# Half-height score and maxima products in a decoder layer: scores and maxima in 64-row tiles, value products by key tile

## The diff under test

- Scores: four products of 64-row halves (57 rows used: a row of ones that carries the maxima, and three planes of 8 rows of each of two head groups), 200 columns each, in place of two of 109 rows and 400 columns.
- Maxima: units of a 64-row half in place of 128 rows, in another order; the last tile (the 4 queries left of each 32) still has all rows. A unit is issued inside the score step, and the score products start with the half that the unit before left free.
- The maxima are transposed by VectorE, and GpSimd subtracts them from the query rows before these are laid out; the TensorE fill `M0` goes.
- Values: eight products a key tile instead of four a step, with four `pr` buffers instead of two.
- Query and key planes go through DRAM, to be laid out by heads; batch 2's context is loaded and normed in the prologue, and the constant rows of `ks` are set there by VectorE.
- TensorE's program is unrolled over all batches.

```diff
-                rows = qbd[s][:, :, :].rearrange("p h q -> p (h q)")[:, P * rt:P * rt + w]
-                nc.tensor.matmul(mxp[unit_slot(s, unit)][0:w, 0:CHW[c]], rows, khi[s][:, CHO[c]:CHO[c] + CHW[c]],
-                                 start=True, stop=True).then_inc(mx_filled, 1)
...
+                    r = tile // QT32
+                    free_half[0] = 1 - r // 2
+                    half = slice(64 * (r // 2), 64 * (r // 2) + 64)
+                    rows = qbd[s][half, tile % QT32, r % 2, :, :].rearrange("p j i -> p (j i)")
+                    nc.tensor.matmul(dst, rows, khi[s][half, keys], start=True, stop=True).then_inc(mx_filled, 1)
...
-                for g in range(2):
-                    group = 2 * h + g
-                    last = nc.tensor.matmul(score[h][0:w, g, :], ks[s][:, group, P * kt:P * kt + w],
-                                            qs[s][:, GW * group:GW * group + GW], start=True, stop=True)
+                for i in range(2):
+                    r = 2 * h + i
+                    for g in (free_half[0], 1 - free_half[0]):
+                        rows = slice(64 * g, 64 * g + 32 + PARTS)
+                        last = nc.tensor.matmul(score[h][:, g, 2 * N * i:2 * N * i + 2 * N],
+                                                ks[s][rows, r, P * kt:P * kt + P],
+                                                qs[s][rows, r, :, :].rearrange("p a q -> p (a q)"), start=True, stop=True)
+                among()
                 last.then_inc(scored, 1)
...
-                pe.wait_ge(exp_done, STEPS * n + u + 1)
-                for c in range(HG):
-                    place = kt * H + 2 * (HG * h + c)
-                    last = nc.tensor.matmul(
-                        pvp[32 * c:32 * c + 2 * VW, 2 * N * h:2 * N * (h + 1)],
-                        vs[s][:, place:place + 2, :].rearrange("p g i -> p (g i)"), pr[h][:, :, c, :],
+                pe.wait_ge(exp_done, STEPS * n + 2 * kt + 2)
+                for h in range(2):
+                    for c in range(HG):
+                        place = kt * H + 2 * (HG * h + c)
+                        last = nc.tensor.matmul(
+                            pvp[32 * c:32 * c + 2 * VW, 2 * N * h:2 * N * (h + 1)],
+                            vs[s][:, place:place + 2, :].rearrange("p g i -> p (g i)"), pr[(2 * kt + h) % 4][:, :, c, :],
...
+                            nc.vector.reduce_max(mx[:, :, 0], mxs[s][:, :, :], AXL.X)
+                            dve.drain()
+                            wait_past(dve, max_taken, n)
+                            nc.vector.transpose(mrow[:, :, :].rearrange("p t i -> p (t i)"),
+                                                mx[:, :, :].rearrange("p t i -> p (t i)")).then_inc(max_done, 1)
...
+                nc.gpsimd.tensor_tensor(qless[:, :, 0:full], src[:, :, 0:full],
+                                        rows[:, 0:HG * full].rearrange("p (g i) -> p g i", g=HG),
+                                        ALU.subtract).then_inc(max_taken, 1)
+                pool.drain()
+                shape = [P, HG, 2, N]
+                nc.gpsimd.tensor_tensor(qs[s][:, :, :, :], qless[:, :, :].unsqueeze(2).to_broadcast(shape),
+                                        pairmask[:, :].unsqueeze(1).unsqueeze(3).to_broadcast(shape),
+                                        ALU.mult).then_inc(qs_done, 1)
...
+                    for i, part in enumerate((khi[s], klo[s])):
+                        sp.dma_start(k_dram[s, i], part[:, :]).then_inc(k_stored, 16)
+                    sp.wait_ge(k_stored, 32 * (n + 1))
+                    for k, i in enumerate((0, 0, 1)):
+                        for j in range(GR):
+                            sp.dma_start(sheets(ks[s], k, j)[:, :, 0:S], heads(k_dram[s, i], j)).then_inc(ks_in[s], 16)
...
                 for u in range(STEPS):
+                    units = mx_units(u, has, UNITS)
...
                     if "C" in has:
-                        score_step(batch, u)
+                        score_step(batch, u, first_unit)
...
-                    if "C" in has and u > 0:
-                        value_step(batch, u - 1)
+                    if "C" in has and u % 2 and u > 1:
+                        value_step(batch, u // 2 - 1)
...
-            phases(pe, phase)
-            value_step(last_batch, STEPS - 1)
+            phases(pe, phase, peeled=B)
+            value_step(last_batch, KT - 1)
```

More of the change, by code:

```diff
@@ L141, in decoder_layer @@
     QW = H * N
-    RT = -(-QW // P)
-    LASTR = QW - (RT - 1) * P
+    QT32 = N // 32
+    REST = N - 32 * QT32
+    RT = HG * QT32 + 1
     CH = 3
@@ L147, in decoder_layer @@
     UNITS = RT * CH
-    MROW = 96
-    DEPTH = MROW + RT
+    PARTS = 1 + 3 * DH
+    UNIT = [(tile, c) for cc in range(QT32) for c in range(CH) for tile in (QT32 * r + cc for r in (2, 0, 3, 1))]
+    UNIT += [(RT - 1, c) for c in range(CH)]
     TF = -(-KT // 4)
@@ L163, in decoder_layer @@
     NF = len(fills_of("ABCD"))
-    assert D == P and STEPS == 2 * KT and KC * KCW == S and B % 2 == 0 and GW <= BANK
+    assert D == P and STEPS == 2 * KT and KC * KCW == S and B % 2 == 0 and GW <= BANK and HG * REST <= 32
     def later(batch, k):
@@ L190, in phases @@
             phase((p // 2, p % 2), stages(p, B))
[L191 to L194, removed]
+        if peeled < B - 2:
+            with eng.Fori(1, (B - peeled) // 2) as j:
+                for s in range(2):
+                    phase((j, s), "ABCD")
+        for p in range(max(B - peeled, 2), B):
             phase((p // 2, p % 2), stages(p, B))
@@ L316, in decoder_layer @@
         wlo = [sb(f"wlo{i}", [P, 3, HID], F16) for i in range(2)]
+        loop_only = ExitStack()
+        qbd = [sb(f"qbd{i}", [P, QT32, 2, HG, 32], F16, loop_only) for i in range(2)]
+        loop_only.close()
         cb = [sb(f"cb{i}", [P, TOK]) for i in range(2)]
@@ L440, in load_context @@
                 n, s = num(batch), batch[1]
[L441 to L446, removed]
+                if not isinstance(n, int) or n > 1:
+                    sp.wait_ge(ctx_normed, n - 1)
+                    wait_past(sp, scored, STEPS * (n - 4) + CONTEXT_AT)
                 src = t["ctx_1024"]
@@ L457, in _ @@
             load_context((0, 1))
+            load_context((1, 0))
             for k in range(TB):
                 pre.taken(sp, "Q", k)
-            for k, part in enumerate((qhi, qlo, qhi)):
-                for g in range(GR):
-                    sp.dma_start(qrows[32 * k:32 * k + 32, g, :], part[32 * g:32 * g + 32, :]).then_inc(qrows_in, 16)
+            for i, part in enumerate((qhi[:, :], qlo[:, 0:TOK])):
+                sp.dma_start(q_dram[i], part).then_inc(q_stored, 16)
+            sp.wait_ge(planes_set, 1)
+            sp.wait_ge(q_stored, 32)
+            for k, i in enumerate((0, 1, 0)):
+                for j in range(GR):
+                    sp.dma_start(sheets(qrows, k, j), heads(q_dram[i], j)).then_inc(qrows_in, 16)
             def load_expert(pair, s):
@@ L480, in phase @@
                         load_expert(0, s)
-                ahead = later(batch, 3)
-                if not isinstance(batch[0], int) or 2 <= num(ahead) < B:
-                    load_context(ahead)
                 if "B" in has:
                     n, s = num(later(batch, 1)), later(batch, 1)[1]
-                    if isinstance(n, int):
-                        wait_past(sp, scored, STEPS * (n - 1))
+                    wait_past(sp, scored, STEPS * (n - 1))
+                    if isinstance(n, int) and n == 0:
+                        sp.wait_ge(ones_done, 1)
                     sp.wait_ge(klo_done, KC * (n + 1))
[L490 to L495, removed]
+                    for i, part in enumerate((khi[s], klo[s])):
+                        sp.dma_start(k_dram[s, i], part[:, :]).then_inc(k_stored, 16)
+                    sp.wait_ge(k_stored, 32 * (n + 1))
+                    for k, i in enumerate((0, 0, 1)):
+                        for j in range(GR):
+                            sp.dma_start(sheets(ks[s], k, j)[:, :, 0:S], heads(k_dram[s, i], j)).then_inc(ks_in[s], 16)
+                ahead = later(batch, 4)
+                if not isinstance(batch[0], int) or 3 <= num(ahead) < B:
+                    load_context(ahead)
+            phases(sp, phase, peeled=6)
             def load_comb(pair, s, cols=slice(0, TOK)):
@@ L570, in _ @@
             nc.gpsimd.tensor_copy(kvmask[:, P:P + H], kvmask[:, 0:H])
-            for k in range(3):
-                pool.drain()
-                nc.gpsimd.tensor_copy(stackmask[32 * k:32 * k + 32, :], headmask[0:32, 0:HG])
             pool.drain()
+            nc.gpsimd.tensor_tensor(halfmask[:, :], headmask[:, 0:2 * HG], headmask[:, 2 * HG:4 * HG], ALU.add)
+            pool.drain()
+            for q in range(4):
+                for a in range(2):
+                    nc.gpsimd.memset(pairmask[32 * q:32 * q + 32, a:a + 1], 1.0 if a == q % 2 else 0.0)
+                    pool.drain()
```

(92 more changed lines are left out.)

89 lines of the change are left out of this document (47 added, 42 removed).

## What the kernel has to compute

```python
qn = _layernorm(q, qln_g, qln_b)
q_ = qn @ Wq.T
kk = _layernorm(k, kvln_g, kvln_b) @ Wk.T
vv = _layernorm(v, kvln_g, kvln_b) @ Wv.T
scores = jnp.einsum('bqhd,bkhd->bhqk', qh, kh) / np.sqrt(DHEAD)
attn = jax.nn.softmax(scores, axis=-1)
y = jnp.einsum('bhqk,bkhd->bqhd', attn, vh).reshape(b, lq, d)
g = jax.nn.sigmoid(qn @ Wg.T + bg)
return y * g @ Wo.T
```

## Where the time went without the edit

| | before |
|---|---|
| median of 3 runs | 1022.23 us |
| the profiled execution's span | 1016.3 us |
| PE busy | 911.3 us (90%) |
| PE weight loads busy | 414.3 us (41%) |
| DVE busy | 693.2 us (68%) |
| ACT busy | 629.0 us (62%) |
| POOL busy | 642.8 us (63%) |
| PE's share of the chain that ended last | 60% |
| mean granted clock | 0.953 |

### Its profile

One profiled execution on the slowest core, in us unless ns is written; L12 is line 12 of the kernel. 1 busy time (PEld: TensorE's weight loads), 2 busy tenths in 40 slices (PEclk: granted clock), 3 DMA queues, 4 the chain that ended last, 5 costly groups with the idle time before them and its releaser, 6 DMA issues.

```text
span 1016.3 us, 21720 instructions
## 1 busy us (share of the span) xinstructions
PE 911.3 (90%) x7093; PEld 414.3 (41%) x7093; DVE 693.2 (68%) x1427; ACT 629.0 (62%) x1072; POOL 642.8 (63%) x751
## 2 busy tenths in 40 slices
PE   6757779999999999999999999999987888998892
PEld 3644333433433433433433433433334344444451
DVE  4577787787777777777777777776546655556644
ACT  3122128678778778778778778776775556666661
POOL 5777856585586586586586587543235466666664
PEclk9657889999999999999999999999999999999997
DMA  5000430203202202202202204101010111111001
GB/s 133 1 1 1 114 81 2 74 2 74 74 2 73 73 0 73 73 6 67 73 13 60 73 20 115 44 14 31 2 51 1 65 64 64 59 37 64 32 1 33
DMA packets 27063, 46.67 MB, mean 46 GB/s; under 512 B 5394, under 2 KB 15354, under 8 KB 27010
## 3 DMA queue, kind: packets, MB, share of 16 engines
q1 hardware_dynamic: 27010, 46.02, 16.7%
HBM read 26.16 MB, written 0.87 MB: 27 GB/s over the span
## 4 chain that ended last, share of the span: by engine, by line
PE 60%; POOL 12%; issue 11%; DVE 7%; ACT 4%; POOLq 2%; DMA 2%; DVEq 1%; SPq 1%; ACTq 0%
PE PS L1461 16%; PE PS L1428 14%; PE PS L1446 14%; POOL hlo L720 7%; PE PS L1297 4%; PE PS L1299 3%; PE PS L1298 3%; DVE mxs L1183 2%; PE PS L1310 2%; POOL wlo L712 1%; POOL tsm L540 1%; PE PS L1363 1%; DVE xe L1217 1%; DMA cb<-comb 1%; ACT exact L771 1%
## 5 line engine op out<-in xcount | busy, mean ns | idle before, releaser
L1183 DVE TENSOR_REDUCE mxs<-PS 128x1 f32<-128x481 f32 (+3 forms) x624 | 397.5, 654 | 127.2 <-PE PS L1428 98.8
L840 ACT ACTIVATE pr<-PS 128x800 f32<-128x800 f32 (+1 forms) x384 | 320.8, 837 | 144.9 <-PE PS L1446 141.6
L1428 PE MATMUL PS<-khi,qbd 128*128 128x481 f16 (+3 forms) x624 | 234.4, 378 | 10.4 <-DVE mxs L1183 10.1
L1461 PE MATMUL PS<-pr,vs 128*18 128x200 f32 x3072 | 205.9, 340 | 3.7 <-ACT pr L840 3.4
L1446 PE MATMUL PS<-qs,ks 109*128 109x400 f16 (+1 forms) x768 | 195.9, 336 | 0.0
L720 POOL TENSOR_TENSOR hlo<-hh,hhi 128x400 f16<-128x400 f32 x128 | 126.9, 1002 | 95.3 <-ACT hhi L902 95.2
L608 POOL TENSOR_TENSOR xlo<-exact,xhi 128x512 f16<-128x512 f32 (+1 forms) x48 | 52.9, 1103 | 138.5 <-ACT exact L763 138.5
L1231 DVE TENSOR_TENSOR hh<-sg,PS 128x400 f32<-128x400 f32 x128 | 72.4, 567 | 95.0 <-ACT sg L909 87.9
L1428 PEld LDWEIGHTS PS<-khi,qbd 128*128 128x128 f16 (+1 forms) x624 | 60.8, 98 | 123.1 <-issue 62.3
L1461 PEld LDWEIGHTS PS<-pr,vs 128*18 128x18 f32 x3072 | 51.8, 96 | 123.9 <-issue 102.3
L909 ACT ACTIVATE sg<-PS 128x400 f32<-128x400 f32 x128 | 63.8, 498 | 47.1 <-PE PS L1299 47.0
(11 more groups left out here) (215 smaller groups left out, 1573.1 us busy)
## 6 DMA issues: line engine op xcount, KB each, us to landing
ks<-khi SPq DMA_DIRECT2D x128, 90.2 KB, 3.1
ct<-in_ctx SPq DMA_DIRECT2D x16, 704.0 KB
ks<-klo SPq DMA_DIRECT2D x64, 90.2 KB, 2.2
cb<-comb SPq DMA_DIRECT2D x6, 800.0 KB, 4.1
wst<-in_L_ffn_Wg SPq DMA_DIRECT2D x8, 256.0 KB, 2.9
wst<-in_L_ffn_Wu SPq DMA_DIRECT2D x8, 256.0 KB, 3.0
wst<-in_L_ffn_Wd SPq DMA_DIRECT2D x8, 256.0 KB, 3.8
cb<-comb SPq DMA_DIRECT2D x2, 600.0 KB, 5.3
```

What stands on the lines that cost most here:

```text
L840: nc.scalar.activation(pr[h][0:w, :, :, :].rearrange("p g h q -> p g (h q)"), score[h][0:w], ACT.Exp, scale=SCALE).then_inc(exp_done, 1)
L1183: nc.vector.reduce_max(mxs[s][0:w, rt, c:c + 1], mxp[unit_slot(s, unit)][0:w, 0:CHW[c]], AXL.X)\
L1428: nc.tensor.matmul(mxp[unit_slot(s, unit)][0:w, 0:CHW[c]], rows, khi[s][:, CHO[c]:CHO[c] + CHW[c]], start=True, stop=True).then_inc(mx_fil ...
L1461: last = nc.tensor.matmul(pvp[32 * c:32 * c + 2 * VW, 2 * N * h:2 * N * (h + 1)], vs[s][:, place:place + 2, :].rearrange("p g i -> p (g i) ...
```

## Expected

The prediction took TensorE's own queue to bound the kernel (PE busy 39.89 of 40 us). Batches 5.3 us shorter, times 14, save 74 us and the prologue adds 2: 1022 - 74 + 2 gives 950 us, range 908 to 990.

## Timing with the edit

Faster: a run takes 1.3% less time than it did.

The changed kernel takes 1009.33 us (median of 4 runs, 1006.73 to 1010.47) against 1021.94 us before: ratio 0.9872, 95% interval 0.9854 to 0.989, so 12.6 us faster. The forecast was 950 us.

What follows compares the result with a forecast made beforehand.

Steps and rivals of the forecast that it cites:

- the halves of the array stream together: Score and maxima products in TensorE's steps: two half-array products stream at once, scores 0.20 us, two units 0.40 us.
- the feared slowdown of the steady part from twice the weight loads: Score products: halves do not stream together, weight loads cost some 0.1 us a step, 34 us, 1056 us; slower 0.10.
- the saving on TensorE's bill: TensorE's steps in a batch: 1.44 to about 1.08 us, times 24 steps 8.6 us, so TensorE needs 29.2 us.
- three engines near 29 us a batch would lose time on each other: Steady part: in-order engines with two maxima banks and two score buffers wait for each other; a batch takes 32.5 us.
- saves some more in turnovers: Value products on TensorE: a value pair for each key tile saves some turnover time, within about 1.08 us a step.
- a remark that VectorE waits more: Steady part: a value block twice as long makes VectorE wait more; no size of its own was given.
- The batch of 37.8 us: Steady part before the change: batch time taken as (496.6 - 383.1) / 3, the base of the 5.3 us gain.
- The prologue: Before the steady part: memsets, context norm and DRAM trips against unrolling PE's program, 0 to 5 us net, 2 in the sum.

## Afterwards

### Why the prediction was right in sign and wrong in size

The main cause: the gain of the half-height tiles is real but smaller than forecast. The change with value products put back after each step takes 34.2 us a batch, against 37.0 before, and the merged value products give 1.0 us a batch of it back (35.2). Before the steady part the change loses 15.2 us. One part of that is shown: small products for the queries' rest hold up the first reduction; with GpSimd making them the first copy of values comes 5.2 us earlier and the kernel takes 8.0 us less. Another was shown in the kernel before only: with half-height maxima units in the two stages without scores, and nothing else changed, TensorE stays at 1.2 GHz there and the kernel takes 13.7 us more. Full-height units in the changed kernel's own prologue were not tried. The batches gain 26.6 us (15 times 1.8, unrounded), less 15.2, which leaves 11.4 us; the profiled span is 11.3 us shorter, the median time 12.6.

- That the halves of the array stream together was right. A maxima unit at 402.69 us and score products at 402.70 us start together, and no run showed the feared slowdown of the steady part from twice the weight loads.
- The term that failed first is the saving on TensorE's bill. The forecast took one step from 1.44 to 1.08 us (0.15 us from the scores, the rest from two maxima units), times 24 steps 8.6 us a batch, and so TensorE down to 29.2 us. By busy time it fell from 36.9 to 30.8 us, 6.1 us. Of that some 2 us are the merge (36.9 to 35.1 us in the kernel before, 33.1 to 30.8 on top of the halves), and only 3.8 us the halves (36.9 to 33.1); the first and the last of these steps also go from two `pr` buffers to four, whose share was not tried alone. The forecast had nearly all 8.6 from the halves. A part of the miss is in the count: the forecast charged two units to each of 24 steps, 48 a batch, while a batch has 39, of which the 3 of the last tile keep all rows. Twelve units at its 0.11 us each are 1.3 us a batch that could not come. One step in the trace does reach 0.52 us for two units and four score products (405.50 to 406.02 us), less than the forecast's 0.60. But a unit overlaps with scores only if both stand side by side in the queue and the unit's bank is free; the one at 403.82 us waited for its bank and then had 0.31 us to itself. How much of the rest is stretches without such a neighbour, and how much the ends of records before waits, which count as busy, was not separated.
- That three engines near 29 us a batch would lose time on each other was right in kind. The loss was given 3.3 us a batch (29.2 to 32.5); 4.4 us of PE's time are idle now, of 35.2. The exchange of two maxima banks with VectorE is a cause: with reductions of half the keys (401 instead of 651 ns) the changed kernel takes 970.0 us, a batch 33.2 us, and 2.7 us are idle; the same cut in the kernel before is worth 0.2 us a batch. The length of the value block is the other: with four products after each step 1.1 us are idle.
- The merged value products were entered as a saving ("saves some more in turnovers"), with a remark that VectorE waits more. The remark should have been a term: merged, TensorE is busy 2.3 us less a batch and idle 3.3 us more (4.4 against 1.1). In the kernel before, where TensorE was full, the merge together with two more `pr` buffers gained 11 us of the kernel's time; beside the halves the merge costs 13.
- The batch of 37.8 us was read from three intervals; over all 15 it is 37.0. The forecast counted from the first: 37.8 - 32.5 = 5.3 us; the kernel had 37.0 - 35.2 = 1.8. The 3.5 us between them are 0.8 from this reading, 1.6 from the bill (30.8 against 29.2) and 1.1 from the waits. In the whole kernel the forecast's batches gained 74 us (14 of them) and the measured ones 26.6, 48 less; with 13 us more in the prologue that is the miss of 59 us within 2.
- The prologue, with its memsets, context norm and trips through DRAM, was priced at 0 to 5 us, 2 in the sum, and cost 15.2 to the first copy of values. The forecast's list had neither of the two causes found, which overlap. Four small `qrest` products take 6.8 us on VectorE just before the first reduction, and TensorE stands still for 8.3 us behind them; with GpSimd making them the kernel takes 1001.3 us, 8.0 less, of which 5.2 lie before the first copy. And the half-height units in the stages without scores: in the kernel before, this alone cost 13.7 us (1035.3 against 1021.7), at a granted clock of 0.50 instead of 0.94 between 111 and 142 us. The two are not to be added. Some 3 us of the 15.2 are not the change's at all: its first maxima unit is issued at 112.2 us instead of 109.4, but in two variants of the kernel before, with the old prologue, it is issued at 112.1 and 112.4. What is left for the memsets, for the trips through DRAM and for the context norm was not tried alone. Neither was the unrolling of TensorE's program.

### What to carry to other kernels

When a full engine's work is cut, price the hand-offs next, not only the other engines' totals: with two buffers between in-order engines, each can wait for the other while neither is full over a batch. Count what a batch really has (39 units, not two a step) before a saving is multiplied. Test merged blocks again after such a cut, since a merge that came with a gain on a full engine (1021.9 to 1010.9 us, with more buffers) can hurt one that now feeds others (996.1 to 1009.3 us). Products of less height can cost the clock where they stand nearly alone, as in the kernel before (13.7 us): in such stages try them at full height first.

### What the runs showed of the hardware that was not expected

- Half-height products alone went with a low clock. With half-height units in the leading stages the granted clock is 0.50 from 111 to 142 us; with units of all rows it is 0.94 in the kernel before, and 0.93 in the run with merged value products, which came to its first unit as late and at as low a clock. The gate projections between the units, which are the same in both kernels, take 2.03 us at their first place for the first of their two kinds of product, instead of 1.02 in the kernel before (where the next such place, from 117.75 us, took 1.91 us too, and those after it 1.02):

```profile
115.50 2.03 PE L1346 MATMUL PS<-grow,ident 100*100 100x512 f32 x2
117.32 1.92 PE L1349 MATMUL PS<-WgTg,XT 128*100 128x128 f32 x8
```

```profile
112.36 1.02 PE L1346 MATMUL PS<-grow,ident 100*100 100x512 f32 x2
113.22 1.04 PE L1349 MATMUL PS<-WgTg,XT 128*100 128x128 f32 x8
```

  (Timelines of PE, first of the run with half-height units, then of the kernel before.) The Trainium skill's page "TensorE: Matmul & The Clock Gate" ties the clock, under "What's actually happening", to how busy TensorE has been. By the records alone the busier run would have had the higher clock; these windows show the reverse, with 27.75 of 31.00 us busy at 0.50 and 23.20 at 0.94. The comparison is not clean, as a low clock itself lengthens the records: 61 products against 90 stand in the window. Nor did full height alone keep the clock up: in the kernel before it is 0.50 from 145 to 155 us, with full-height units and 8.8 of 10 us busy. What decides is open. In the steady part, where half-height scores and units overlap and full-height products stand between them, the clock is 1.00 after the change as before.
- The four `qrest` products took 0.64 us each on GpSimd and 0.83 to 2.97 us on VectorE (one tile's instructions in the two runs). Why VectorE took so long was not tried.

```profile
L1131 DVE TENSOR_TENSOR qrest<-qhi,headmask x4: 829/1652/2968, 113.6 to 119.6; 128x256 f16<-128x256 f16 x4
```

```profile
L723 POOL TENSOR_TENSOR qrest<-qhi,headmask x4: 642/643/644, 113.5 to 115.3; 128x256 f16<-128x256 f16 x4
```
